# Initial state of a Mamba layer: B moved from the stationary operand of the sums to VectorE, dt*x to a padded stationary operand

## The diff under test

Now VectorE multiplies the exponentials by B (masked), a scalar per partition (a token is a partition), in 16 operations of 128x512 for each unit of 4 channel blocks. The transposed dt*x is copied by VectorE into a zeroed buffer `pre_u`, in runs of 8 columns, and slices of 32 columns of it (8 channels and 24 zeros) are the stationary operand. The moving operand is 16 states x 8 channels. Each sum gives all products of 8 channels by 8 channels, and at the end VectorE keeps the equal ones with a mask and reduces them; two transposes and eight copies there go. The sums of a step run 7 steps behind its arguments. Buffers and banks are laid out anew.

```diff
+UNIT = NB // 2                       # 4
+UNIT_STEPS = UNIT
+RUN = 8
+BY_RUN = ROWS // RUN                 # 4
+N_PER_STEP = NS // UNIT_STEPS        # 4
+SUM_LAG = 2 * UNIT_STEPS - 1         # 7
...
-                to = pre_p[:, g % P_RING, 2 * half:2 * half + 2, :, :].rearrange("p a n c -> p (a n c)")
-                nc.scalar.activation(to, ARG_HALF[half], ACT.Exp).then_inc(exp_done, 1)
+                to = pre_p[:, k % 2, :, first_column:first_column + 2 * ROWS].rearrange("p n (a c) -> p n a c", c=ROWS)
+                nc.scalar.activation(to, ARG_HALF[half].rearrange("p (a n c) -> p n a c", a=2, n=NS), ACT.Exp).then_inc(exp_done, 1)
...
-            def pre_weigh(g):
-                weights = pre_p[:, g % P_RING, :, :, :]
-                column = g % 4 * P
-                dtx_t = DTXT[g // 4 % 2][:, column:column + P].rearrange("p (a c) -> p a c", c=ROWS)
-                nc.vector.tensor_tensor(weights, weights, dtx_t.unsqueeze(2).broadcast_to([P, 4, NS, ROWS]), ALU.mult)\
-                    .then_inc(weighed, 1)
+            def spread_u(k):
+                to = pre_u[half].rearrange("p i q (a z) -> p (i q a) z", z=ROWS)[:, :, ROWS - RUN:]
+                nc.vector.tensor_copy(to, UT.rearrange("p (g c) -> p g c", c=RUN)).then_inc(u_ready, 1)
+            def pre_weigh(k, n):
+                weights = pre_p[:, k % 2, n, :]
+                ins = nc.vector.tensor_scalar(weights, weights, pre_bt[:, m % B_RING, blk, n:n + 1], None, ALU.mult)
+            def weigh_step(s):
+                k, part = divmod(s - UNIT_STEPS, UNIT_STEPS)
+                if part == 0:
+                    spread_u(k)
+                for n in range(part * N_PER_STEP, (part + 1) * N_PER_STEP):
+                    pre_weigh(k, n)
...
-            def sum_over_t(j):
-                for n in range(NS):
-                    column = Z_CENTRE - (dp * 4 + n // 4)
-                    ins = nc.tensor.matmul(ACC[n % 4 * ROWS:(n % 4 + 1) * ROWS, 0:2 * P], pre_z[:, b % 2, n, column:column + ROWS],
-                                           pre_p[:, slot:slot + 2, :, n, :].rearrange("p s a c -> p (s a) c"),
...
+            def sum_over_t(k, j):
+                for a in range(BY_RUN):
+                    column = ROWS - RUN + a * (ROWS - RUN)
+                    for q in range(4):
+                        of = j * P + q * ROWS + a * RUN
+                        ins = nc.tensor.matmul(ACC[half][q * ROWS:(q + 1) * ROWS, j * P:(j + 1) * P],
+                                               pre_u[half][:, j, q, column:column + ROWS], pre_p[:, k % 2, :, of:of + RUN],
...
             for s in range(GROUPS):
-                if s in DTXT_STEP:
-                    transpose_dtx(DTXT_STEP[s])
+                if s % UNIT_STEPS == UNIT_STEPS - 1:
+                    transpose_u(s // UNIT_STEPS)
                 make_arg(s)
...
-                for j in SUM_T_STEP.get(s, ()):
-                    sum_over_t(j)
...
+                if s >= SUM_LAG:
+                    sum_over_t(*divmod(s - SUM_LAG, UNIT))
+            for s in range(GROUPS, GROUPS + SUM_LAG):
+                sum_over_t(*divmod(s - SUM_LAG, UNIT))
...
-            dve.wait_ge(summed, GROUPS // 2)
-            nc.vector.tensor_copy(acc_sb[:, :], ACC[:, 0:2 * P]).then_inc(acc_copied, 1)
-            dve.wait_ge(state_full, 1)
...
+            for s in range(GROUPS, GROUPS + UNIT_STEPS):
+                weigh_step(s)
+            dve.wait_ge(summed, GROUPS)
             for half in range(2):
+                nc.vector.tensor_tensor(own_state[:, UNIT * half:UNIT * (half + 1), :, :].rearrange("p i n c -> p (i n) c"),
+                                        ACC[half].rearrange("p (g c) -> p g c", c=RUN),
+                                        same_run[:, :].unsqueeze(1).broadcast_to([P, UNIT * NS, RUN]), ALU.mult)\
+                    .then_inc(state_chosen, 1)
+            nc.vector.tensor_reduce(carry[:, 0, :, :].rearrange("p n i -> p i n"), own_state[:, :, :, :], AX.X, ALU.add)\
+                .then_inc(state_copied, 1)
```

More of the change, by code:

```diff
@@ L298 @@
 START_STEP = {when(m, 1, 6): m for m in range(1, PRE_CHUNKS)}
[L299 to L311, removed]
 ABS_LOAD_AT = {18 + 6 * n: n for n in range(2 * KM)}
 ABS_STEP = {s: n for n, s in enumerate((10, 26, 45, 64, 82, 98, 118, 140))}
-Z_STEP = {b * NB - 1: b for b in range(2, GROUPS // NB)}
+MASK_STEP = {when(m, 1, 4): m for m in range(1, PRE_CHUNKS)}
 CORR_STEP = when(OWN, 2, -8)
@@ L460, in early @@
             room_at[0] += (size + 31) // 32 * 32
-            assert where["dtx"] + room_at[0] <= where["dbu"]
+            assert where["dtx"] + room_at[0] <= where["bb"]
             return over(name, shape, "dtx", here)
-        pre_e = early("pre_e", [P, E_RING, PRE_T])
-        pre_p = early("pre_p", [P, P_RING, 4, NS, ROWS])
+        pre_x1a = early("pre_x1a", [P, UNIT, PRE_T])
+        pre_xd = early("pre_xd", [PRE_XD, PRE_T])
+        pre_u1 = early("pre_u1", [P, UNIT, 4, BY_RUN * ROWS])
@@ L466, in layer @@
+        pre_p = early("pre_p", [P, 2, NS, WIDE])
         diag_a = early("diag_a", [P, NB, NS, ROWS])
-        pre_z = early("pre_z", [P, 2, NS, Z_WIDTH])
-        acc_sb = over("acc_sb", [P, 2 * P], "wout", 0)
-        pre_x1 = early("pre_x1", [P, NB, PRE_T])
+        pre_u = [over("pre_u0", [P, UNIT, 4, BY_RUN * ROWS], "xt", 4 * KM * TC), pre_u1]
+        own_state = over("own_state", [P, NB, NS, RUN], "z", 0)
         HALF_BYTES = 4 * NB * TC
-        pre_x = [over("pre_x0", [P, NB, PRE_T], "dt", 0), pre_x1, over("pre_x2", [P, NB, PRE_T], "x", 0)]
+        R_BYTES = (4 * NB * (PRE_T + 1) + 31) // 32 * 32
@@ new lines, in layer, with pre_xt, pre_e, pre_x_half @@
+        pre_rounded = over("pre_rounded", [P, 2, PRE_T], "dt", HALF_BYTES + R_BYTES)
+        pre_xt0 = over("pre_xt0", [P, KM, PRE_T + HALO], "soft", 0)
+        pre_xt1 = over("pre_xt1", [P, KM, PRE_T + HALO], "dtx", room_at[0] - 4 * NB * NS * ROWS - 4 * NS * WIDE)
+        def pre_xt(m):
+            return pre_xt1 if m == 1 else pre_xt0
+        def pre_e(b):
+            return pre_es[b % E_RING // 2][:, b % 2, :]
+        def pre_x_half(m, half):
+            if m % X_RING == 1:
+                return (pre_x1a, pre_x1b)[half][:, :, :]
+            return (pre_x0 if m % X_RING == 0 else pre_x2)[:, UNIT * half:UNIT * (half + 1), :]
@@ L477, in layer, with pre_x @@
+        def pre_x(m, i):
+            return pre_x_half(m, i // UNIT)[:, i % UNIT, :]
         pre_xz = [over(f"pre_xz{n}", [P, TC], "rounded", skip) for n, skip in enumerate((0, 4 * TC, 12 * TC))]
@@ L486, in layer @@
         ARG_HALF = [psum[:, A_BANK + 2 * i:A_BANK + 2 * i + 2, :].rearrange("p a b -> p (a b)") for i in range(2)]
-        ACC = psum[:, ACC_BANK, :]
-        DTXT = [psum[:, D_BANK + i, :] for i in range(2)]
+        ACC = [psum[:, ACC_BANK + half, :] for half in range(2)]
+        UT = psum[:, U_BANK, :]
         XT = DA
@@ L491, in layer @@
         OP = [Y[0], Y[1], G[0], G[1]]
-        pre_xt_in = [sem(f"pre_xt_in{i}") for i in range(2)]
+        pre_xt_in = sem("pre_xt_in")
         pre_win_in = [sem(f"pre_win_in{i}") for i in range(2)]
@@ L505, in layer @@
         diag_set = sem("diag_set")
-        z_zero = sem("z_zero")
-        pre_z_ready = sem("pre_z_ready")
+        u_zero = sem("u_zero")
+        same_run_set = sem("same_run_set")
+        masked = sem("masked")
         pre_e_ready = sem("pre_e_ready")
@@ L517, in layer @@
         pre_r_ready = sem("pre_r_ready")
-        dtxt_full = sem("dtxt_full")
+        ut_full = sem("ut_full")
+        u_ready = sem("u_ready")
         arg_full = sem("arg_full")
@@ L798, in _ @@
             for b in range(2, OWN * NB):
+                if b % NB == 1 and b // NB >= 3:
+                    load_pre_xt(b // NB)
                 load_pre_win(b)
@@ L808, in _ @@
                     load_piece(piece, n, piece_in)
-                m = b // NB + 1
-                if b % NB == 1 and m < PRE_CHUNKS:
-                    load_pre_xt(m)
+                if b == NB + 1:
+                    load_pre_xt(2)
             for i in range(NB):
@@ L975, in pre_start, with mask_b @@
                 nc.gpsimd.tensor_copy(pre_r[m % 2][:, :, 0:1], pre_r[1 - m % 2][:, :, PRE_T:PRE_T + 1]).then_inc(pre_start_set, 1)
-            def place_b(b):
-                m, blk = divmod(b, PRE_BLOCKS)
+            def mask_b(m):
                 pool.wait_ge(pre_read["bt"], m + 1)
[L981 to L984, removed]
+                rows = pre_bt[:, m % B_RING, :, :]
+                there = pre_mask[:, m * PRE_BLOCKS:(m + 1) * PRE_BLOCKS].unsqueeze(2).broadcast_to([P, PRE_BLOCKS, NS])
+                nc.gpsimd.tensor_tensor(rows, rows, there, ALU.mult).then_inc(masked, 1)
             pool.wait_ge(ident_set, 1)
@@ L988, in _ @@
             make_diag_row()
-            nc.gpsimd.memset(pre_z[:, :, :, :], 0.0).then_inc(z_zero, 1)
+            for half in range(2):
+                nc.gpsimd.memset(pre_u[half][:, :, :, :], 0.0).then_inc(u_zero, 1)
```

(77 more changed lines are left out.)

105 lines of the change are left out of this document (61 added, 44 removed).

## The program it belongs to

```python
# hidden (2, 4096, 512), d_inner 1024, d_state 16, dt_rank 64
x, z = split(einsum('bld,ed->ble', hidden, in_proj_w))
x = silu(causal_conv4(x) + conv_b)
dt, Bm, Cm = split(einsum('bld,ed->ble', x, x_proj_w))
dt = softplus(einsum('blr,dr->bld', dt, dt_proj_w) + dt_proj_b)
A = -exp(A_log)
def step(h, t):                    # h: (batch, d_inner, d_state)
    h = exp(dt[t] * A) * h + dt[t] * Bm[t] * x[t]
    return h, (h * Cm[t]).sum(d_state)
y = scan(step, 0) + x * D
out = einsum('bld,ed->ble', y * silu(z), out_proj_w)
# then layernorm(hidden + out), an FFN with ternary weights, and a second layernorm
```

## The kernel as it stood

| | before |
|---|---|
| median of three runs | 1463.35 us |
| span of the profiled execution, slowest core | 1484.3 us |
| spans of the 8 cores in it | 1451.8 to 1484.3 us |
| TensorE (PE) busy | 1346.1 us, 91% |
| VectorE (DVE) busy | 1235.5 us, 83% |
| ScalarE (ACT) busy | 1042.8 us, 70% |
| GpSimd (POOL) busy | 542.2 us, 37% |

### Profiler output for the unedited kernel

One profiled execution on the slowest core, in us unless ns is written; L12 is line 12 of the kernel. 1 busy time (PEld: TensorE's weight loads), 2 busy tenths in 40 slices (PEclk: granted clock), 3 DMA queues, 4 the chain that ended last, 5 costly groups with the idle time before them and its releaser, 6 DMA issues.

```text
span 1484.3 us, 22901 instructions; the slowest of 8 cores (1451.8 to 1484.3 us)
## 1 busy us (share of the span) xinstructions
PE 1346.1 (91%) x8556; PEld 732.1 (49%) x8556; DVE 1235.5 (83%) x1242; ACT 1042.8 (70%) x1684; POOL 542.2 (37%) x486
## 2 busy tenths in 40 slices
PE   7879899999999999999989977899979888689997
PEld 3434334444443444433333325676556665567875
DVE  5678979999899999997786779998889989686754
ACT  3567858878778687785675857889888797772221
POOL 3220211202112021120120129887799888670000
PEclk9989999999999999998887888999999999899999
DMA  5301202111112010110000006333245466210101
GB/s 140 104 26 30 72 15 65 37 56 45 44 32 70 22 58 15 58 51 15 22 1 30 1 26 173 107 115 104 63 126 178 118 190 182 57 51 0 58 15 43
DMA packets 53934, 97.00 MB, mean 65 GB/s; under 512 B 6368, under 2 KB 10592, under 8 KB 53824
## 3 DMA queue, kind: packets, MB, share of 16 engines
q1 hardware_dynamic: 53824, 95.54, 21.6%
HBM read 91.26 MB, written 4.26 MB: 64 GB/s over the span
## 4 chain that ended last, share of the span: by engine, by line
PE 49%; DVE 24%; ACT 9%; issue 8%; POOL 8%; DMA 1%; SPq 0%; DVEq 0%; POOLq 0%; ACTq 0%
PE psum L2104 9%; PE psum L2118 9%; DVE pre_p L1641 8%; PE psum L2036 7%; POOL dbu L1039 6%; DVE h L1491 6%; PE psum L2241 4%; PE psum L2267 4%; DVE pre_x L1602 3%; PE psum L2061 3%; PE psum L2050 2%; PE psum L1970 2%; PE psum L2080 2%; ACT ch L1103 2%; PE psum L1976 2%
## 5 line engine op out<-in xcount | busy, mean ns | idle before, releaser
L1641 DVE TENSOR_TENSOR pre_p<-pre_p,psum 128x2048 f32<-128x2048 f32 x192 | 437.5, 2280 | 91.5 <-ACT pre_p L1267 89.0
L1267 ACT ACTIVATE pre_p<-psum 128x1024 f32<-128x1024 f32 x384 | 373.0, 1026 | 126.7 <-PE psum L2104 125.6
L1491 DVE TENSOR_TENSOR_SCAN h<-psum,carry,dbu 128x512 f32<-128x512 f32 x256 | 316.6, 1271 | 44.9 <-ACT psum L1090 28.0
L1039 POOL TENSOR_TENSOR dbu<-dtx,bb 128x1024 f32<-128x1024 f32 x128 | 303.8, 2374 | 1.9 <-DMA bb<-b_rows 1.5
L2104 PE MATMUL psum<-diag_a,pre_r 32*128 32x512 f32 x1536 | 262.0, 673 | 13.5 <-ACT pre_p L1267 13.5
L2118 PE MATMUL psum<-pre_p,pre_z 128*32 128x256 f32 x3072 | 203.0, 409 | 14.6 <-DVE pre_p L1641 14.6
L1970 PE MATMUL psum<-ident,h 128*128 128x128 f32 x1024 | 159.5, 285 | 58.7 <-ACT ch L1103 32.8
L1090 ACT ACTIVATE psum<-dt,aneg 128x512 f32<-128x512 f32 x256 | 181.1, 709 | 44.6 <-DVE h L1491 41.9
L1103 ACT ACTIVATE ch<-psum,ct 128x256 f32<-128x256 f32 x436 | 185.4, 487 | 33.5 <-PE psum L1970 33.2
L962 POOL TENSOR_TENSOR pre_e<-pre_e,pre_rounded 128x384 f32<-128x384 f32 x64 | 69.1, 1080 | 370.5 <-ACT pre_e L1259 370.4
L2036 PE MATMUL psum<-pre_xt,win 128*128 128x387 f32 x512 | 188.8, 513 | 14.1 <-DMA pre_xt<-x_pre 5.3
(11 more groups left out here) (140 smaller groups left out, 1601.8 us busy)
## 6 DMA issues: line engine op xcount, KB each, us to landing
bb<-b_rows SPq DMA_DIRECT2D x128, 256.0 KB, 3.9
win<-w_in SPq DMA_DIRECT2D x96, 256.0 KB, 2.7
piece<-w SPq DMA_DIRECT2D x8, 1024.0 KB, 6.6
raw<-w SPq DMA_DIRECT2D x8, 1024.0 KB, 8.2
pre_xt<-x_pre SPq DMA_DIRECT2D x7, 774.0 KB, 5.1
wout<-w_out SPq DMA_DIRECT2D x8, 256.0 KB, 5.5
xres<-x_tm SPq DMA_DIRECT2D x2, 1024.0 KB, 8.5
x<-xres SPq DMA_DIRECT2D x2, 1024.0 KB, 6.4
```

Of the source, the lines that this page charges most:

```text
L1039: nc.gpsimd.tensor_tensor(dbu[:, u % 2, :, :], dtx[:, pair(q), :], bb[:, u % BB_RING:u % BB_RING + 1, :].to_broadcast([P, 2, TC]), ALU.mul ...
L1267: nc.scalar.activation(to, ARG_HALF[half], ACT.Exp).then_inc(exp_done, 1)
L1491: nc.vector.tensor_tensor_scan(h[:, H_SLOT[u], j, :], DA[j][:, :], dbu[:, u % 2, j, :], carry[:, c.par, n, i:i + 1], ALU.mult, ALU.add).th ...
L1641: nc.vector.tensor_tensor(weights, weights, dtx_t.unsqueeze(2).broadcast_to([P, 4, NS, ROWS]), ALU.mult)\
```

## On the chip

The edit cost 3.5% of the run time.

The changed kernel takes 1513.87 us (median of four runs, 1513.54 to 1514.96), against 1463.01 us before (median of four). The ratio is 1.0347, with a 95% interval of 1.0332 to 1.0363: slower by 50.9 us. In some executions the cores of one die run some per cent longer at a lower granted clock, whatever the kernel; the ratios leave such executions out, the page of the kernel before is of a core of such a die (core 3), and so the steps and the tail are compared on core 6, of the other die.

The account below looks back on a forecast made before the run. The prediction took TensorE, which works in order, to bound the step, with VectorE adding only the last few per cent. It summed 1463 + 38 (sums) - 28 (idle time back) + 5 (tail) = 1478 us, range 1443 to 1560 us.

Parts of the forecast that it names:

- the three terms: For the whole kernel: sums in each step +38 us, idle TensorE time that comes back -28 us, longer tail +5 us.
- The relief of VectorE: In the steps, mostly early: idle TensorE times that VectorE caused come back, about 28 us less.
- the sums: TensorE's sums in each step: 0.2 us a step, +38 us; +19 us if by columns, +185 us if by records.
- TensorE bounds the steps: In the 192 steps of some 3.9 us: TensorE, working in order, sets the pace; VectorE only adds the last few per cent.
- The four operations of a step: VectorE's weighing in a step: four scalar operations of 512 columns, about 380 ns each, 1.5 us together.
- The tail: After the last exponential: four steps of weighing (6 us) and four of sums, less transposes and copies that go, +5 us.
- The way to the other side: In the steps: sums go purely by columns and TensorE loses nearly all idle time, about 1448 us; faster had chance 0.34.

## Looking back

### Why the prediction was wrong

The direction and the range held; the size did not, and of the three terms that made the forecast of 15 us more, none was right. The kernel became 50.9 us slower, by three costs of similar size. Sums in every step cost 16 to 17 us (put alone into the kernel before: 1480.6 against 1464.5 us, and 17.4 us in the steps). GpSimd working beside VectorE costs 15 to 17 us more in the steps than it did before (a cut of GpSimd's work took 23.5 us off the steps of the changed kernel and 6.5 off those before on one core, 24 and 8 in the medians over four cores). The longer tail costs 11.6 us, which the traces show and no run isolated. The relief of VectorE, the one gain, is worth 6 us (measured in the kernel before). That adds up to 37 to 40 of the 50.9 us; the rest, 11 to 14 us, is not assigned. The lower clock in the waits and the later start of the weighing are candidates that were not run alone, and about 4 us of the difference lie behind the start of the scan over the core's own tokens (602.2 against 598.0 us, the median of four cores).

Two of the misses nearly cancelled, by luck: the sums were priced 21 us too high and the relief of VectorE 22 us too high. The step that made the kernel so much slower than forecast is a term that the prediction put at nothing, what GpSimd costs VectorE, beside a tail taken too short. With GpSimd's two operations cut short and the sums in pairs the changed kernel took 1469.4 us, 20 us above the kernel before with the same cut (1449.3 us); 12 of these lie in the tail and 5 in the steps.

- That TensorE bounds the steps and VectorE only adds the last few per cent was right. With VectorE's product cut from 2.28 to 1.88 us, more than the change relieves it by, the kernel before gained 6 us, 0.4%. The steady stretch agrees: VectorE's busy time fell from 95 to 84 us of 100 and TensorE's stayed at 96.
- The sums were put at 38 us, between 19 us if they go by columns and 185 us if by records. Measured alone it is 16 to 17 us, near the lower bound: 32 records of 128 columns take 1.08 us and 32 of 256 take 1.93. Doubling the records was almost free: with the sums of two steps in one burst, 64 records of 128 columns take 1.88 us where 32 of 256 took 1.86. What remains is the one more burst in two steps (2.02 us in two bursts), some 0.15 us.
- That 28 us of idle TensorE time would come back from VectorE failed as well. In the kernel before, TensorE idled only 13.4 us for VectorE's product in the steps, and 7.5 us for ScalarE's exponentials. With VectorE relieved it idled 2.5 and 19.8 us, and 6 us came back. Behind the wait that ended last stood another, nearly as late. In the changed kernel the relief was smaller still: the products took 55.6 us less of VectorE, the convolution's taps 32.5 us more.
- The four operations of a step were priced at 1.5 us, from operations of the same kind that GpSimd did not slow. Without it they take 1.67 us here, but beside it 3.02, and TensorE, which takes its work in order, then stood for 2.31 us. The taps of the convolution are slowed likewise, from 0.62 to 1.0 us each, and 113 of 192 of them now stand beside GpSimd where 27 did. The prediction had no term for either; with GpSimd's work cut short TensorE's waits for the weighing in the steps fell from 15.4 to about 1 us. The Trainium skill, "SBUF — State Buffer", section "Who interferes with whom", has this block between a VectorE operation in a two-port mode and GpSimd; the trace agrees for the weighing, and it also shows that the old product, with one operand in PSUM, had been free of it (2.28 us either way).
- The tail was put at 5 us and grew by 11.6. The four steps of weighing took 11.0 us and not 6, as GpSimd makes the first `dbu` (an input of the own scan) beside them, and the four sums behind them took 5.04 us where four took 3.70 just before the wait.
- The way to the other side, sums purely by columns and no idle time, had its first half come true (16 to 17 us against the 19 us named for it) and the kernel was still 50.9 us slower. Its second half was the wrong one.

The granted clock from 250 to 650 us was 0.99 before, 0.97 in the changed kernel and 0.95 where the sums came in pairs, which is also the order of TensorE's idle time there (13, 18 and 30 us of 400). Total idle time alone does not set it: with the sums in every step of the kernel before TensorE idled 16 us at a clock of 1.00. Sums in pairs gained nothing in the changed kernel alone (1521 against 1514 us, with a wide interval), yet 13 us with GpSimd's work cut (1469 against 1482 us). The clock and the waits for ScalarE do not explain that, as both moved alike in the two cases (0.97 to 0.95 and 1.00 to 0.97; 15 to 32 us and 16 to 33 us). What differs are the waits for the weighing in the steps, which grew from 15 to 28 us in the one and stayed near 1 us in the other.

### What to carry to other kernels

Before an operation is exchanged for a faster form, look at what GpSimd does at that time: GpSimd may slow the fast form where it did not slow the old one, and then both lose. Look too at which other operations the new order puts beside GpSimd. Price it from rows that overlap as the new place will. When two engines are both nearly full, cut the idle time of the fuller one by releaser, and look at how late the second releaser is; only the gap between the two can be won. A unit that must be whole before the next engine starts puts its whole length behind the last input, so a deeper pipeline has to be charged at its end too.

### What the runs showed of the hardware

- Matmuls with a 32-column stationary operand, going round four column groups, keep their rate when the moving operand is halved: 32 loads and 32 matmul records of 128 columns in 1.08 us, about 32 ns for a load and a matmul (1.01 us from the first to the next instruction, by 32). No fixed cost per record shows down to there: in one burst, 64 records of 128 columns take 1.88 us and 32 of 256 take 1.86.
- tensor_scalar of 128x512 float32 in SBUF with a scalar per partition takes 0.40 us from start to start; four of them take 1.67 us with GpSimd idle and up to 3.02 us beside it. GpSimd loses too: its 128x384 tensor_tensor took 1.70 us there against a mean of 1.08 before. At the end of the steps one weighing operation took 2.58 us beside a 128x1024 product of GpSimd of 2.54 us.
- scalar_tensor_tensor of 128x384 float32 with both tensors in SBUF takes 0.62 us without GpSimd and 1.0 us in the mean beside it. A tensor_tensor of 128x2048 with one operand in PSUM takes 2.28 us either way.
- TensorE's clock was lower behind a wait: four sums took 3.70 us at a granted clock of 1.00, then after 8.96 us of idling 5.04 us, at 0.58 in their first 3.3 us. The Trainium skill, "TensorE: Matmul & The Clock Gate", section "HAM oscillation — how this bites in real kernels", tells of kernels whose pauses let the clock drop; the trace agrees here, behind the 8.96 us. From 250 to 650 us the clock was 0.99, 0.97 and 0.95 for 13, 18 and 30 us idle, but 1.00 for 16 us idle in the kernel before with its sums in every step.
